# A graph layer with linear attention and two experts on one Trainium2 core: sums two steps behind, evictions ahead of a step's rows, rows five slots ahead, fewer TensorE signals

## The chip, the cores and the metric

The kernel runs on one core of a Trainium2 chip. The metric is the device time of the whole kernel in microseconds (us). The core has TensorE (matmuls; PE in the profile), VectorE (DVE), ScalarE (ACT), GpSimd (POOL) and SyncE (SP), each with its own instruction stream; they meet only through semaphores. DMA transfers are issued from the SP, ACT and POOL streams and run on 16 DMA engines of the core.

## The reference

There are 6250 rows (nodes) of 512 features and 100000 edges, sorted by their target. With `xn = layernorm(x)`:

```python
agg = segment_sum(xn[src], dst, 6250); ah = agg / max(degree, 1)
gnn = xn @ W1.T + b1 + ah @ W2.T + b2
q, k = relu(xn @ Wq.T), relu(xn @ Wk.T); v = xn @ Wv.T      # 16 heads of 32
vk = einsum("bnhc,bnhd->bhcd", pad_with_ones(v), k)         # a sum over all nodes
mix = ((q applied to vk) / its last column) @ Wp.T + bp
x2 = x + gnn + mix
xn2 = layernorm(x2); one softmax pools all nodes, and picks the 2 best of 8 experts
out = x2 + sum of the 2 experts' gelu(gelu(xn2 @ w1 + b1) @ w2 + b2) * gate
```

## The kernel before, in words

The rows are handled in T = 49 tiles of 128 rows; the last has TAIL = 106. Each float32 operand of a large product is split into a high and a low float16 part, and the product is three float16 products (`three`, L534: high by high and high by low, L538 and L539, then low by high, L543): 12 matmuls of 512 columns for a tile and a weight.

Stage 1, the k loop. One step i for each tile, in `for i in range(-1, T + 1)` of PE (L675). PE computes k(i) = xn(i) @ Wk.T into one of two banks (12 matmuls at L538, L539 and L543), and then adds tile i-1 to the four 128x512 sums of `k` against the natural rows (12 matmuls, L696 to L698; called G here). ACT evicts k(i) twice, as float32 `k32` (L969) and as float16 high part in `khl` (L971; two buffers). POOL makes the low part (L496) and the column sum `kacc` (L499), for the steps up to KP = 28; DVE does it after that (L1264, L1267). G(i-1) waits for that low part (`klo_made`).

The same loop normalizes the rows. Slot n of `normalize` (ACT L866, DVE L1110) handles several tiles at a time: ACT writes the normalized row of tile n-1 in float32 (L870) and as float16 natural row (L875), and the root of tile n's variance (L881); DVE makes the reciprocals of tile n-1 (L1115 to L1118), the low half of the natural row of tile n-2 (L1124), and tile n's statistics (L1129). `norm_slots(i)` gives a step one or two slots, in turn; LEAD = 6 slots lie ahead of the loop. Natural rows of tile t stand in the transposed store `xT` at place t + OFF, with OFF = 3, and the last NS = 3 in other buffers. `turn(t)` (ACT L915, issue L921) starts the DMA that transposes the natural rows of tile t into `xT[:, t]`, which k(t) waits for; it has to wait until G(t-3) has read what stood there. SP stores natural rows to `table` in DRAM (L387), and loads rows of x into six places (L367).

In most of the steps up to 21 a weight is also transposed (`prepare`, PE L571, the matmuls at L593, evicted by ACT and DVE), or edge numbers are. A `prepare` waits until the one two before it is evicted. `less_last` (ACT L924) subtracts a weight's last column from the others. ACT's order within a step is: `norm_slots(i)`, `prepare`, `less_last` in steps 1 and 3, the evictions of k(i), `turn(i + 2)`.

Stage 2, one time, between the loops: the sums become the attention matrix M.

Stage 3, the layers (`layer`, PE L737), one for each tile. POOL fetches neighbours' rows from `table`, 128 edges of 2 KB in a fetch (L511), 784 fetches in all, into a ring of 16 blocks, given back in groups of four. DVE writes a one-hot matrix for each group (L1187) and PE sums with it (L607, L608). PE further computes the query, the two graph weights and the attention product of a tile, with transposes of three intermediates (L749, L756, L790). Matmuls of one column against zeros (L625, L633, L662; dummies from here on) carry `oh_used`, `released` and `agg_made`. The first 16 fetches run during the k loop; the 17th waits for the first group that is given back.

Stage 4: the two chosen experts over all tiles.

## Time and profile before

| | us |
|---|---|
| median of three runs (lowest, highest) | 1652.5 (1649.96, 1655.64) |
| the profiled execution's own time | 1656.18 |
| its span, first to last instruction | 1654.4 |
| PE busy (share of the span) | 1527.6 (92%) |
| DVE busy | 1064.2 (64%) |
| POOL busy | 872.7 (53%) |
| ACT busy | 608.9 (37%) |
| mean granted TensorE clock | 0.98 |

Matmuls overlap in the records (a record is 0.38 long, and the next one starts 0.21 or 0.22 later), so PE's busy time is no sum of work; the starts tell the pace. DMA-issuing instructions are not counted as busy: an ACT that issues a transposing DMA looks idle.

### The profile page before, as it was taken

The page shows a single profiled execution, that of the slowest core. Times are in us where ns is not written, and L with a number is a line of the kernel's source. Part 1 is how long each engine was busy: PE and PEld are TensorE (multiplying, and loading weights), DVE is VectorE, ACT ScalarE, POOL GpSimd, SP SyncE. Part 2 cuts the span into 40 slices and gives each one's busy share as a digit, 9 for nine tenths or more (in the row PEclk, how much of TensorE's full clock was granted, in tenths as well). Part 3 has the DMA queues.
Part 4 walks back from the last instruction along what each step waited for, and adds up shares of the span by engine and source line. Part 5 has one row for each costly group of instructions (what it writes and reads, how often), then busy time and mean ns, then how long its engine had stood idle before and what let it go on. Part 6 is the DMA issues. An engine that isn't in the chain of part 4 may idle for free.

```text
span 1654.4 us, 29256 instructions
## 1 busy us (share of the span) xinstructions
PE 1527.6 (92%) x7546; PEld 733.7 (44%) x7547; DVE 1064.2 (64%) x2216; ACT 608.9 (37%) x997; POOL 872.7 (53%) x873
## 2 busy tenths in 40 slices
PE   5899899989999899999999999999999998999997
PEld 2444344534444444444444444444444444444443
DVE  8777522256666666666666666666666667666667
ACT  5677622112232222222222222222222234555554
POOL 3345440067777777777777777777777730000000
PEclk8999999999999999999999999999999998999998
DMA  9967672257777777777777777777777743122223
GB/s 290 226 180 177 139 161 51 64 171 226 229 231 226 223 225 220 222 229 229 224 224 227 227 225 225 230 224 222 224 227 225 227 124 121 52 101 101 101 101 114
DMA packets 165342, 308.82 MB, mean 187 GB/s; under 512 B 70378, under 2 KB 72964, under 8 KB 165036
## 3 DMA queue, kind: packets, MB, share of 16 engines
q0 software_dynamic: 62720, 205.57, 42.6%
q1 hardware_dynamic: 34912, 59.68, 11.2%
q10 hardware_dynamic: 67660, 42.96, 10.4%
q8 instruction: 24, 0.39, 0.1%
q14 instruction: 26, 0.21, 0.0%
HBM read 255.80 MB, written 39.49 MB: 178 GB/s over the span
## 4 chain that ended last, share of the span: by engine, by line
PE 40%; POOL 30%; issue 11%; DMA 4%; DVE 2%; ACT 0%; DVEq 0%; SPq 0%; ACTq 0%; POOLq 0%
POOL ring L511 30%; PE bank L538 9%; PE bank L543 9%; PE bank L539 9%; PE bank L607 4%; PE bank L608 3%; DMA ring<-table,src_col 3%; PE bank L696 1%; PE bank L698 1%; PE bank L697 1%; DVE ring L1526 1%; PE bank L550 1%; PE bank L790 1%; PE bank L749 0%; PE bank L756 0%
## 5 line engine op out<-in xcount | busy, mean ns | idle before, releaser
L511 POOL DMA_INDIRECT ring<-table,src_col x784 | 782.4, 998 | 341.4 <-issue 234.7
L607 PE MATMUL bank<-ring,onehot 128*128 x830 | 316.2, 381 | 70.5 <-issue 47.2
L608 PE MATMUL bank<-ring,onehot 128*128 x830 | 316.0, 381 | 0.0
L538 PE MATMUL bank<-wts,xT 128*128 128x512 f16 x588 | 226.1, 385 | 12.7 <-DMA xT<-xT 6.7
L539 PE MATMUL bank<-wts,xT 128*128 128x512 f16 x588 | 226.6, 385 | 0.0
L1187 DVE TENSOR_TENSOR onehot<-iota_t,dst_col 128x512 f32 x244 | 169.1, 693 | 37.7 <-DVE iota_t L1181 31.5
L607 PEld LDWEIGHTS bank<-ring,onehot 128*128 x830 | 80.7, 97 | 179.3 <-issue 102.5
L912 ACT ACTIVATE work<-bank,rd 128x512 f32<-128x512 f32 x49 | 33.7, 688 | 329.1 <-DVE rd L1198 268.0
L543 PE MATMUL bank<-wts,xT 128*128 128x512 f16 x588 | 154.4, 386 | 0.0
L539 PE MATMUL bank<-wts,work 128*128 128x512 f16 x392 | 151.1, 385 | 0.0
L538 PE MATMUL bank<-wts,work 128*128 128x512 f16 x392 | 151.0, 385 | 0.0
L608 PEld LDWEIGHTS bank<-ring,onehot 128*128 x830 | 80.7, 97 | 75.2 <-issue 0.3
L1195 DVE TENSOR_SCALAR dg<-bank 128x1 f32<-128x1 f32 x49 | 7.8, 158 | 160.6 <-PE bank L662 160.4
L543 PE MATMUL bank<-wts,work 128*128 128x512 f16 x392 | 101.8, 383 | 0.0
L496 POOL TENSOR_TENSOR work<-work 128x512 f16<-128x512 f32 x29 | 34.0, 1174 | 111.3 <-ACT work L971 111.3
L1000 ACT ACTIVATE std<-mv,epsc 128x1 f32<-128x1 f32 x49 | 14.4, 294 | 211.5 <-DVE mv L1348 211.5
L538 PEld LDWEIGHTS bank<-wts,xT 128*128 (+1 forms) x588 | 57.9, 99 | 77.2 <-DMA xT<-xT 8.1
L1062 ACT ACTIVATE work<-work 128x512 f32<-128x512 f32 x98 | 61.8, 630 | 80.2 <-DVE work L1536 79.1
L543 PEld LDWEIGHTS bank<-wts,xT 128*128 (+1 forms) x588 | 58.5, 100 | 72.5 <-issue 5.5
L539 PEld LDWEIGHTS bank<-wts,xT 128*128 (+1 forms) x588 | 58.0, 99 | 57.9 <-issue 3.2
L1536 DVE SCALAR_TENSOR_TENSOR work<-bank,mix,work 128x512 f32<-128x512 f32 x98 | 69.9, 746 | 15.4 <-PE bank L543 9.8
L1526 DVE SCALAR_TENSOR_TENSOR ring<-work,gexp,ring 128x512 f32 (+1 forms) x98 | 73.3, 748 | 8.8 <-DVE ring L1526 3.7
(277 smaller groups left out, 2636.4 us busy)
## 6 DMA issues: line engine op xcount, KB each, us to landing
ring<-table,src_col POOLq DMA_INDIRECT x784, 3.8
x_rows<-work ACTq DMA_DIRECT2D x49, 256.0 KB, 3.9
work<-in_x ACTq DMA_DIRECT2D x48, 256.0 KB
ring<-x_rows SPq DMA_DIRECT2D x12, 1024.0 KB, 5.3
out_x<-ring SPq DMA_DIRECT2D x12, 1024.0 KB
table<-xT SPq DMA_DIRECT2D x46, 256.0 KB, 2.2
ring<-in_x SPq DMA_DIRECT2D x42, 256.0 KB, 2.7
xT<-in_L_mix_qkv_weight SPq DMA_DIRECT2D x2, 1024.0 KB, 9.5
```

What stands on the lines that cost most here:

```text
L496: pool.tensor_tensor(out=khl[i % 2][:, D:2 * D], in0=k32, in1=khl[i % 2][:, 0:D], op=ALU.subtract).then_inc(s["klo_made"], 1)
L511: pool.indirect_dma_start(ring[:, n, :], None, table[:, :], bass.IndirectOffsetOnAxis(ap=ap, axis=0)).then_inc(slot_loaded[n], 16)
L538: mm(out_, wh(c), mh(c), start=first and c == 0, stop=False)
L539: mm(out_, wh(c), ml(c), start=False, stop=False)
L543: r = mm(out_, wl(c), mh(c), start=False, stop=last and c == n - 1)
L607: mm(ps_agg[:, :], w[:, k, :], rows[:, k, 0:D], start=start, stop=False, skip_group_check=True)
L608: r = mm(ps_agg[:, :], w[:, k, :], rows[:, k, D:2 * D], start=False, stop=stop, skip_group_check=True)
L912: F(ah[:, k % SLOTS, :], ps_agg[:, :], ACT.Copy, scale=rd[:]).then_inc(s["ah_made"], 1)
L1062: F(act2[:, j % 2, e], pre[:, j % 2, e], ACT.Gelu).then_inc(s["act_made"], 1)
L1187: V.tensor_tensor(onehot[:, bass.ds((q + t) % OG * U, U), :], iota_t[:, None, :].to_broadcast([P, U, P]), dst_col[:, bass.ds(q % GROUPS * ...
L1526: r = V.scalar_tensor_tensor(out=y, in0=act2[:, j % 2, e], scalar=gexp[:, e:e + 1], in1=y, op0=ALU.mult, op1=ALU.add)
L1536: V.scalar_tensor_tensor(out=pre[:, j % 2, e], in0=bank[4 + 2 * (j % 2) + e][:, :], scalar=mix[:, 4:5], in1=b2b[:, e], op0=ALU.mult, op1=A ...
```

## The change

In the k loop G runs two steps behind k(i) in place of one, and `khl` has three buffers. Natural rows stand five places ahead (OFF = 5, NS = 5), so that `turn(t)` waits for G(t-5); the buffers of the last five tiles are `ksb`, three of `work` and `awb`. ACT's order in a step is `turn(i + 2)`, `prepare`, the evictions of k(i), `norm_slots(i)`, `less_last` (now in steps 4 and 6). LEAD is 4, KP 30. POOL's two subtractions of a last column are four instructions each. The scales of Wq and of the graph weights are spread apart (steps 6 and 10). The load and the store of the last tile go as 96 and 10 rows. In the layers the dummies for `oh_used` and `agg_made` are gone: a group's last matmul signals `released` or `agg_made`, DVE's one-hots wait for `released`, and `turned_ah`/`turned_p` and `lin_made`/`turned_x2` are one signal each, `turned` and `lin_done`.

```diff
-NS = 3
+NS = 5
-OFF = 3
-LEAD = 6
+OFF = 5
+LEAD = 4
+def parts(n):
+
+    whole = n // 16 * 16
+    return [(0, n)] if whole == n else [(0, whole), (whole, n)]
...
-KP = 28
+KP = 30
...
-    n = LEAD + (3 * (i + 1) + 1) // 2
-    return range(n, min(LEAD + (3 * (i + 2) + 1) // 2, T + 2))
+    n = LEAD + 3 * (i + 1) // 2
+    return range(n, min(LEAD + 3 * (i + 2) // 2, T + 2))
...
-                    sp.dma_start(xin[0:n, t % XI, :], x[t * P:t * P + n, :]).then_inc(x_loaded[t % XI], 16)
+                    for a, b in parts(n):
+                        sp.dma_start(xin[a:b, t % XI, :], x[t * P + a:t * P + b, :]).then_inc(x_loaded[t % XI], 16)
...
-                link(pool.tensor_tensor(out=raw_w[k][:, :, 0:D - 1], in0=raw_w[k][:, :, 0:D - 1],
-                                        in1=raw_w[k][:, :, D - 1:D].to_broadcast([P, C, D - 1]), op=ALU.subtract))
+                for a in range(C):
+                    link(pool.tensor_tensor(out=raw_w[k][:, a, 0:D - 1], in0=raw_w[k][:, a, 0:D - 1],
+                                            in1=raw_w[k][:, a, D - 1:D].to_broadcast([P, D - 1]), op=ALU.subtract))
...
-                    add(0, stop=True).then_inc(s["oh_used"], 1)
+                    add(0, stop=True).then_inc(s["agg_made"], 1)
...
-                    d = mm(ps_deg[:, 0:1], zero16[:], ones16[:, 0:1], start=True, stop=True, skip_group_check=True)
...
-                d.then_inc(s["oh_used"], 1)
...
-                t = i - 1
+                t = i - 2
                 if t >= 0:
                     pe.wait_ge(s["klo_made"], t + 1)
...
-                    r.then_inc(s["turned_ah"], 1)
...
-                    r.then_inc(s["turned_p"], 1)
+                    r.then_inc(s["turned"], 1)
...
-                    r.then_inc(s["turned_x2"], 1)
+                if real(i - 1) or real(i - 2):
+                    r.then_inc(s["lin_done"], 1)
...
             for i in range(-1, T):
-                for n in norm_slots(i):
-                    normalize(n)
+                if i >= 0:
+                    turn(i + 2)
                 for kind, c in STEPS.get(i, ()):
                     prepare(done, kind, c)
                     done += 1
-                if i in (1, 3):
-                    k = {1: G1, 3: G2}[i]
+                if i >= 0:
+                    act.wait_ge(s["k_made"], i + 1)
+                    after(act, s["klo_made"], i)
+                    after(act, s["kacc_made"], i)
+                    F(k32, k_bank(i)[:, :], ACT.Relu, scale=SK).then_inc(s["k32_made"], 1)
+                    after(act, s["g_made"], i - 2)
+                    F(khl[i % 3][:, 0:D], k_bank(i)[:, :], ACT.Relu, scale=SK).then_inc(s["khi_made"], 1)
+                for n in norm_slots(i):
+                    normalize(n)
+                if i in (4, 6):
+                    k = {4: G1, 6: G2}[i]
                     less_last(raw_w[k], (w_loaded[k], 16), s["weights_ready"])
...
-                if i >= 0:
...
-                    after(act, s["g_made"], i - 1)
-                    F(khl[i % 2][:, 0:D], k_bank(i)[:, :], ACT.Relu, scale=SK).then_inc(s["khi_made"], 1)
-                    turn(i + 2)
```

Where this moves instructions is shown for two places. The first is ACT from the evictions of Wk's transposes to the start of the second step, in the kernel before: L881 ends a slot of `normalize`, L899 is a `prepare`, L969 and L971 are the evictions of k(0), L921 is `turn(2)`.

```order
L899 ACTIVATE ring<-bank 128x512 [waits steps_turned]
L870 ACTIVATE ring<-ring,nmr,rstd 128x512 [waits lo_made,nmr_made]
L875 ACTIVATE xT<-ring,nmr,rstd 128x511 [waits wk_turned]
L876 ACTIVATE xT<-unit 128x2
L881 ACTIVATE std<-mv,epsc 128x1 [waits mv_made]
L899 ACTIVATE ring<-bank 128x512 [waits steps_turned]
L969 ACTIVATE work<-bank 128x512 [waits k_made]
L971 ACTIVATE work<-bank 128x512
L921 DMA_TRANSPOSE xT<-xT 128x8x128 [waits lo_made,hi_made]
```

The same place of ACT in the changed kernel, where `prepare` is L903, the evictions are L966 and L968 and the transpose is L925.

```order
L903 ACTIVATE ring<-bank 128x512 [waits steps_turned]
L874 ACTIVATE ring<-ring,nmr,rstd 128x512 [waits lo_made,nmr_made]
L879 ACTIVATE xT<-ring,nmr,rstd 128x511
L880 ACTIVATE xT<-unit 128x2
L885 ACTIVATE std<-mv,epsc 128x1 [waits mv_made]
L925 DMA_TRANSPOSE xT<-xT 128x8x128 [waits lo_made,hi_made]
L903 ACTIVATE ring<-bank 128x512 [waits steps_turned]
L966 ACTIVATE work<-bank 128x512 [waits k_made]
L968 ACTIVATE work<-bank 128x512
```

Of the slots, that of n = 8 stood between the two `prepare` in the kernel before, and slots 4 to 7 stood ahead of the first; now slot 4 stands between them and none of 4 to 7 ahead. `turn(2)` came after the evictions of k(0), and comes now ahead of them and of the second `prepare`.

The second place is PE from k(1) on, in the kernel before: L593 is a `prepare`, L538 to L543 on bank4 are k(1), and L696 begins G(0).

```order
L593 MATMUL bank6<-ident,xT 128x128 x3
L538 MATMUL bank4<-wts,xT 128x512 [waits tile_turned1]
...
L543 MATMUL bank4<-wts,xT 128x512 x4
L696 MATMUL bank0<-work,xT 128x512 [waits klo_made]
L697 MATMUL bank0<-work,xT 128x512
```

The same place of PE in the changed kernel, where L603 is a `prepare`, L548 to L553 are k(1) on bank4 and then k(2) on bank5, and L700 begins G(0).

```order
L603 MATMUL bank6<-ident,xT 128x128 x3
L548 MATMUL bank4<-wts,xT 128x512 [waits tile_turned1]
...
L553 MATMUL bank4<-wts,xT 128x512 x4
L603 MATMUL bank7<-ident,xT 128x128 [waits w_loaded2,steps_dve,steps_act]
L603 MATMUL bank7<-ident,xT 128x128 x3
L548 MATMUL bank5<-wts,xT 128x512 [waits khi_made,k32_made,tile_turned2]
...
L553 MATMUL bank5<-wts,xT 128x512 x4
L700 MATMUL bank0<-work,xT 128x512 [waits klo_made]
```

G(0) comes after k(2) in place of k(1); every later G stands one k product further back too.

## Rows read from the trace of the kernel before

**Rows 1.** The chain that ended last, shares by line (page, part 4)

```profile
POOL ring L511 30%; PE bank L538 9%; PE bank L543 9%; PE bank L539 9%; PE bank L607 4%; PE bank L608 3%; DMA ring<-table,src_col 3%; PE bank L696 1%; PE bank L698 1%; PE bank L697 1%; DVE ring L1526 1%; PE bank L550 1%; PE bank L790 1%; PE bank L749 0%; PE bank L756 0%
```

**Rows 2.** Busy time by stretch: start:end, length, engines with instructions, clock, DMA

```profile
core 0: us, PE busy (x) PEld busy (x) DVE busy (x) ACT busy (x) POOL busy (x), PEclk, DMA share, GB/s
23.18:93.99 70.81, 56.58 (x242) 26.20 (x243) 50.75 (x116) 49.74 (x108) 23.63 (x18) 0.86 0.90 229
93.99:182.30 88.31, 86.22 (x428) 41.27 (x426) 64.63 (x162) 65.06 (x137) 43.60 (x32) 1.00 0.69 177
182.30:228.00 45.70, 39.70 (x175) 16.99 (x174) 14.35 (x39) 19.02 (x40) 21.32 (x19) 0.96 0.67 118
336.00:1341.00 1005.00, 934.20 (x4774) 457.05 (x4775) 670.02 (x1436) 288.52 (x426) 766.82 (x768) 0.99 0.76 225
```

**Rows 3.** All fetches on POOL: duration ns min/median/max, starts; what they waited for

```profile
L511 POOL DMA_INDIRECT ring<-table,src_col x784: 943/949/1461, 219.0 to 1339.1; - x196
...
  PE bank L608: 5.2, 17
```

**Rows 4.** Groups from 400 to 1300 us: PE's wait ahead of one-hot matmuls

```profile
L607 PE MATMUL bank<-ring,onehot 128*128 x735 | 279.1, 380 | 60.3 <-issue 43.6 <-SPq L396 16.6
```

**Rows 5.** POOL in order of time: the 17th fetch

```profile
336.06 0.95 POOL L511 DMA_INDIRECT ring<-table,src_col  x1 [96.92 <-PE bank L633]
```

**Rows 6.** Who PE waited for, 23 to 94 us: total, times, longest

```profile
PE bank L593 <- ACT ring L899: 8.6, 1, 8.6
...
PE bank L696 <- POOL work L496: 2.9, 1, 2.9
PE bank L538 <- DMA xT<-xT: 2.2, 1, 2.2
```

**Rows 7.** Who PE waited for, 93.99 to 321.2 us

```profile
PE bank L538 <- DMA xT<-xT: 4.4, 2, 3.6
PE bank L696 <- POOL work L496: 2.8, 6, 1.3
```

**Rows 8.** PE in order of time: the first matmuls of k(47) and k(48)

```profile
308.25 0.38 PE L538 MATMUL bank<-wts,xT 128*128 128x512 f16 x1
...
313.43 0.38 PE L538 MATMUL bank<-wts,xT 128*128 128x512 f16 x1
```

**Rows 9.** ACT in order of time: two slots, the first prepare, turn(2)

```profile
31.24 0.81 ACT L870 ACTIVATE ring<-ring,nmr,rstd 128x512 f32<-128x512 f32 x1 [0.73 <-DVE nmr L1118]
...
33.76 0.81 ACT L870 ACTIVATE ring<-ring,nmr,rstd 128x512 f32<-128x512 f32 x1 [0.73 <-DVE nmr L1118]
...
35.46 0.57 ACT L899 ACTIVATE ring<-bank 128x512 f32<-128x512 f32 x1
...
37.77 1.51 ACTq L921 DMA_TRANSPOSE xT<-xT  x1
```

**Rows 10.** Transposes issued at L921 from 30 to 60 us

```profile
DMA to landing us min/median/max: 4.7/9.0/9.3
```

**Rows 11.** The same line, 80 to 170 us: duration of the issue, ns

```profile
L921 ACTq DMA_TRANSPOSE xT<-xT x15: 1247/1249/1258, 82.4 to 164.3; - x15
```

**Rows 12.** The same line, 160 to 230 us

```profile
DMA to landing us min/median/max: 3.0/4.0/8.8
```

**Rows 13.** DMA view 182 to 190 us: busy tenths of 16 engines, 0.2 us each

```profile
DMA  5997001399991111110101111999999999999999
```

**Rows 14.** DVE and POOL in order of time, around 23 us

```profile
23.52 3.31 DVE L1124 TENSOR_TENSOR xT<-ring,xT 128x511 f16<-128x511 f32 x1
...
22.69 3.59 POOL L484 TENSOR_TENSOR xT<-xT 128x2044 f32<-128x2044 f32 x1 [3.46 <-DMA xT<-in_L_mix_qkv_weight]
```

**Rows 15.** PE in order of time: a dummy and the matmul after it

```profile
1325.22 0.17 PE L625 MATMUL bank<-ones,zero 128*128 128x1 f16 x1
1325.25 0.38 PE L538 MATMUL bank<-wts,work 128*128 128x512 f16 x1
```

**Rows 16.** DVE in order of time: what stands ahead of x2's eviction

```profile
1352.13 0.69 DVE L1332 TENSOR_TENSOR xT<-bank,xT 128x512 f16<-128x512 f32 x1 [3.29 <-ACT xT L995]
```

109 lines of the change are left out of this document (53 added, 56 removed).

## The prediction

> **What bounds the kernel now.** I read the chain of waits first. POOL's fetches hold 30% of it, k products and G most of the rest [rows 1]. Busy time by stretch then shows two regimes. From 336 to 1341 us POOL is busy 766.8 us with 768 fetches, one every 1005 / 768 = 1.309 us [rows 2], and waits for PE's release only 5.2 us [rows 3], while PE waits 60.3 us in 43 layers ahead of its one-hot matmuls, 1.4 us a layer [rows 4]. So the layers run at POOL's pace, counted from the 17th fetch, which waited 96.9 us for the first group given back at 336.06 [rows 5]. What comes before that, the k loop (23.2 to 321.2 us) and the 15 us between, is on the path: if the loop ends x earlier, the 17th fetch, the last (1339.1 [rows 3]) and the end all come x earlier.
>
> In the loop PE needs 5.18 us for a clean step [rows 8]: 49 steps are 253.8 us, of 298.0. The 44 us between are weight and edge transposes, and losses. The losses: PE waited 8.6 us for ACT's first eviction of a `prepare`, 2.9 for a low part, 2.2 for a transposing DMA [rows 6]; later 4.4 for transposes and 2.8 for low parts [rows 7]. Together 20.9. Then the clock: in the first 70.8 us its mean is 0.86, in 182 to 228 us 0.96 [rows 2]; by the shares missing that is at most 9.9 + 1.8 us, some of it while PE waited anyway. I take 7 + 1.7. The losses sum to 21 (to 94 us) and 9 (after), some 30.
>
> **The change, the first steps.** ACT reached the first `prepare` at 35.46 behind slots of 2.52 us each (31.24 to 33.76), and then turn(2) at 37.77 [rows 9]. Now no slot between 4 and 7 stands ahead of that `prepare`, which then is free at about 23, and turn(2) comes once slot 4 is done. Four slots went in 25.2 to 35.3; three fewer take away 3 x 2.52 = 7.6, and slot 4 itself waits for DVE's low half, which took 3.31 us (23.52 to 26.83) [rows 14]. I put turn(2) at 26.7. A trace row and a rule meet here. POOL's subtraction held 22.69 to 26.28, and DVE's began inside it and ended 0.55 after it [rows 14]. By the Trainium skill, SBUF — State Buffer, section "SBUF: two separate sides", a DVE instruction with two SBUF inputs and a GpSimd one exclude each other for a whole instruction; POOL's piece is now a quarter as long. By that rule turn(2) comes near 25.7, without it near 27.7: 1 us either way of the sum.
>
> Next a chain by hand. An ACT step costs turn 1.25 [rows 11], of which I expose 1.1; `prepare` and two evictions, 0.5 each; 1.75 for one slot, 1.75 + 2.52 for two. That is about 4.3 and 6.8, in turn, and 3 more for `less_last` in steps 4 and 6. Beginning at 26.7, steps 1 to 7 begin at 33.5, 37.8, 44.6, 48.9, 58.7, 63.0 and 72.8. Early transposes land in 9.0 [rows 10], later ones in 4.0 [rows 12]. So k(2) can start at 35.7, k(3) at 42.5, and k(4) to k(8) follow at PE's pace (48.1, 53.7, 60, 65.6, 71.2); k(9) needs the transpose issued at 72.8, so 77. PE still waits about 4.5 us between k(1) and k(3), and I leave 6.3 us of half clock: the ramp that the trace has, k(1), which now follows at once at the low level, and 2 us behind the pauses. Losses by then: 10.8 in place of 22. k(9) begins near 79.5 in place of 93.99, with one G fewer behind it (2.6 us, owed at the end). Gain 11.5. Bounds: no pause at all, 18; transposes that land in 9 throughout and `less_last` on the path, 5.
>
> **The rest of the loop.** G a step later takes away the 2.8 of low parts: `khl` has three buffers, and POOL's low part has a whole step more. The 3.6 us wait at 191 belongs to a transpose that took 8.8 us against a median of 4.0 [rows 12], just while the load of the 106 rows ran: one or two tenths of 16 engines busy from 184.2 to 187.0, and then all at few bytes [rows 13]. That alone would also fit mere crowding, in which case 96 and 10 rows change nothing and 3.6 + 1.7 us stay. By the Trainium skill, DMA: Bandwidth & Descriptors, section "Why a DMA increments its semaphore by 16 and not by 1", the number of engines is the largest up to 16 that divides the partitions: 2 for 106, 16 for 96. The row's one to two tenths agree with it. By the rule those 5.3 us go, by crowding they stay; the turn issued a place earlier in the step covers most of a late landing in either case, so I count them as gained. The wait of 0.8 near 225 (the rest of the 4.4 [rows 7]) goes because late turns are now issued a step ahead.
>
> What comes in its place is ACT. From 94 to 182 us it is busy 65.1 of 88.3 [rows 2], and 15 issues of 1.25 [rows 11] make that 84: 95%. PE without its waits needs about 85 there. The same slots, evictions and turns remain, only moved, so ACT and PE end close together; ACT's pair of steps (one slot, then two) adds to 11.1 by my figures and to 11.6 if one more wait of 0.5 is exposed in a pair, PE's to 11.24. I leave 2.5 us of ACT's lateness, bounds 0 and 8. Gain of this part 9 - 2.5 = 6.5, bounds 1 and 9. POOL's steps 29 and 30 delay its first 16 fetches to about 205; they take 20 us and are wanted at 316, so that costs nothing. SP's two more DMAs and DVE's added wait ahead of `ksb` lie beside PE too. Where POOL's early subtraction no longer blocks DVE, k(0) may start up to 1 us sooner; I take 0.5.
>
> **The layers.** A dummy costs PE 0.03 us: the next matmul starts 0.03 after it [rows 15]. Four or five fewer in a layer are 0.15, and go into PE's wait for fetches. Only behind the last fetches, where PE itself is the chain, are two layers' worth of them gained: 0.3. The merged signals make ACT wait for four more transposes, 0.44 us. For `lin_done` this is nothing: DVE's x2 eviction already stood behind a subtraction that waits for the last transposes (3.29 us at 1352.13 [rows 16]). For `turned` the value is needed only after the first groups and the first graph weight, some 5 us on. Both at 0; if the cover is gone, see the slower rival.
>
> **The sum.** 11.5 + 6.5 + 0.5 + 0.3 = 18.8, say 19. The profiled execution took 1656.18 (span 1654.4 and 1.8 around it), so it would be 1637.2; it lay 3.7 above the median of its runs, and from 1652.5 I get 1633.5.
>
> **The rivals.**
> First, everything late goes: PE is never held by ACT, and early transposes land in 5 us. Gain 18 + 9 + 1 = 28, so 1624.5. For it: late in the loop steps are perfectly clean [rows 8]; against: ACT at 95%.
> Second, ACT takes the place of the waits: its pair of steps takes 12.0, and early landings stay at 9. Then 5 + 1 + 1 = 7 are gained, 1645.5. For it: ACT's load [rows 2] and that DMA is busy 0.90 in the first stretch [rows 2].
> Third, no difference: what the loop gains is lost again, because POOL's fetches get longer. They range from 943 to 1461 ns with a median of 949 [rows 3], so something stretches some; a mean 0.025 us longer times 768 is 19 us. The mix of DVE's work in the layers doesn't change, which speaks against it. 1652.
> Fourth, slower: in the layers both merged signals land on the path. ACT evicts the transposed sums only after the second four transposes, DVE x2 only after the last four, and PE waits twice 0.44 in each layer. PE has 1.4 us a layer to spare [rows 4], so it decides only once this grows past that, say when DVE's late x2 in turn delays PE's next transposes and the loop of waits closes at 2.3 us a layer: 49 x (2.3 - 1.4) = 44, less 19, gives 1677. The row of 1352 speaks against it [rows 16].
>
> **How the numbers follow.** Forecast 0.60, first rival 0.10, second 0.16, third 0.06, fourth 0.05; 0.03 for something I don't see, half of it slower. The forecast's own range is 1628 to 1640. The stated range, 1624 to 1645, takes in the first two rivals nearly whole, and leaves out under 2 in 10. Runs of this kernel lie within 0.3% of one another, some 5 us, so that much counts as no change: faster is the forecast and both of the first rivals but for their edge, 0.86; same 0.07; slower 0.07.
>
> **What would show it.** In the changed profile PE's first long wait (8.6 for a `prepare`) is gone, k(9) starts near 79, and the loop ends near 303 in place of 321. PE's waits for low parts are gone; if its waits for `prepare` or for evictions from ACT come up between 94 and 182, the second rival holds. No transpose near the last load takes 8.8. The 17th fetch starts near 318, 1005 us from it to the last, and PE waits about 1.5 us a layer for fetches. A longer fetch stretch with the same count makes it the third, a PE wait for ACT or DVE within the layers the fourth. A loop that ends after 312 makes the prediction wrong.

## The result, and the profile after

The changed kernel takes 1657.5 us (median of 34 runs, 1648.6 to 1664.4) beside 1652.5 for the kernel before (34 runs, 1645.1 to 1661.4). The ratio is 1.0030, with a 95% interval of 1.0018 to 1.0042: slower by 5 us, where I had forecast 19 faster. Its profiled execution took 1654.95 (span 1652.8, clock 0.977), which happens to be a little under the profiled execution of before. One trace of each is therefore not enough here, and both kernels were profiled once more later on.

Busy time of the changed kernel by stretch (columns as in [rows 2]):

```profile
core 0: us, PE busy (x) PEld busy (x) DVE busy (x) ACT busy (x) POOL busy (x), PEclk, DMA share, GB/s
23.00:94.00 71.00, 62.99 (x284) 29.82 (x283) 46.00 (x117) 53.03 (x114) 30.32 (x27) 0.93 0.89 236
94.00:182.00 88.00, 78.94 (x365) 37.89 (x366) 51.64 (x148) 54.82 (x115) 32.37 (x27) 0.92 0.57 152
182.00:228.00 46.00, 46.00 (x215) 20.88 (x214) 20.85 (x57) 27.39 (x59) 24.96 (x22) 1.00 0.64 162
332.00:1336.00 1004.00, 931.50 (x4524) 450.97 (x4524) 670.95 (x1432) 286.91 (x422) 768.78 (x767) 0.99 0.76 224
```

Against [rows 2] the first stretch is better (clock 0.93 for 0.86), the third is full, and the second is worse: 94 to 182 us was clean before (86.2 busy in 88.3, clock 1.00) and is now 78.9 in 88.0 at 0.92. In the last line POOL is busy 768.8 us with 767 fetches, against 766.8 with 768.

Who PE waited for in the changed kernel, first 23 to 94 us, then 94 to 182 (total, times, longest):

```profile
PE bank L603 <- issue: 5.0, 2, 2.8
PE bank L548 <- DVE wts L1246: 3.8, 1, 3.8
PE bank L548 <- DMA xT<-xT: 1.7, 2, 1.2
PE bank L565 <- issue: 0.7, 1, 0.7
...
PE bank L593 <- ACT xT L976: 3.7, 1, 3.7
PE bank L603 <- issue: 3.2, 1, 3.2
PE bank L598 <- issue: 2.4, 1, 2.4
```

The 8.6 of [rows 6] is gone, and from 182 us to the loop's end there is no wait left, so [rows 7] is answered too. New are the waits ahead of L603, L593 and L598: these are `prepare`'s matmuls. (One of the two ahead of L603 before 94 us, 2.1 at 32.5, lies in the early steps, where some waiting was forecast.)

The milestones of both traces of each kernel (start of the matmul or fetch, us):

| | before | before, again | after | after, again | forecast |
|---|---|---|---|---|---|
| k(5) | 70.2 | 69.8 | 53.5 | 53.8 | 53.7 |
| k(9) | 94.0 | 93.5 | 81.6 | 80.3 | 79.5 |
| k(18) | 147.1 | 146.5 | 149.8 | 146.5 | |
| k(48) | 313.4 | 312.5 | 306.5 | 303.2 | |
| 17th fetch | 336.1 | 335.1 | 331.8 | 328.4 | 318 |
| from it to the last fetch | 1003.1 | 995.3 | 1004.3 | 1006.5 | 1005 |
| last fetch to the end | 315.3 | 316.9 | 316.8 | 316.8 | 315 |

So two things went wrong. The loop gained 12 to 13 us by k(9) and had lost all of it by k(18): from k(9) to k(18) the kernel before takes 53.1 and 53.0, the changed one 68.2 and 66.1. From k(18) to k(48) it gains again, 156.7 in both traces for 166.3 and 166.0. And in the layers the changed kernel needs 1004 to 1007 for its 768 fetches, where the kernel before takes 1003 in one trace and 995 in the other.

### The profile page after: what moved, and what is told of

The parts are those of the page before. It is cut to its first block, busy times and chain, and to the rows that moved or that the text cites. A ratio compares the mean times of both kernels' runs of the same rounds, so it can differ in the third digit from the quotient of the medians.

```text
span 1652.8 us, 28731 instructions
## 1 busy us (share of the span) xinstructions
PE 1529.5 (93%) x7304; PEld 731.5 (44%) x7305; DVE 1053.3 (64%) x2218; ACT 608.5 (37%) x997; POOL 877.0 (53%) x883
## 4 chain that ended last, share of the span: by engine, by line
PE 54%; POOL 24%; issue 10%; DMA 5%; DVE 2%; ACT 1%; DVEq 0%; SPq 0%; ACTq 0%
POOL ring L521 24%; PE bank L548 11%; PE bank L549 11%; PE bank L553 11%; PE bank L617 5%; PE bank L618 5%; DMA ring<-table,src_col 4%; PE bank L700 2%; PE bank L701 2%; PE bank L702 2%; PE bank L793 1%; DVE ring L1534 1%; PE bank L753 1%; PE bank L759 1%; PE bank L603 0%
## 5 line engine op out<-in xcount | busy, mean ns | idle before, releaser
L521 POOL DMA_INDIRECT ring<-table,src_col x784 | 786.2, 1003 | 331.1 <-issue 230.1
L617 PE MATMUL bank<-ring,onehot 128*128 x830 | 316.9, 382 | 72.8 <-issue 38.8
L548 PE MATMUL bank<-wts,xT 128*128 128x512 f16 x588 | 228.6, 389 | 8.1 <-DVE wts L1246 3.8
L1193 DVE TENSOR_TENSOR onehot<-iota_t,dst_col 128x512 f32 x244 | 169.0, 693 | 59.7 <-DVE iota_t L1187 35.7
L553 PE MATMUL bank<-wts,xT 128*128 128x512 f16 x588 | 154.3, 386 | 0.0
L548 PE MATMUL bank<-wts,work 128*128 128x512 f16 x392 | 152.8, 390 | 0.0
L553 PE MATMUL bank<-wts,work 128*128 128x512 f16 x392 | 101.8, 383 | 0.0
L548 PEld LDWEIGHTS bank<-wts,xT 128*128 (+1 forms) x588 | 58.6, 100 | 73.0 <-issue 9.5
L553 PEld LDWEIGHTS bank<-wts,xT 128*128 (+1 forms) x588 | 58.5, 100 | 72.6 <-issue 5.8
L1005 ACT ACT_TABLE_LOAD x48 | 61.6, 1283 | 72.8 <-DVE mv L1358 72.2
```

What stands on the lines that cost most here:

```text
L521: pool.indirect_dma_start(ring[:, n, :], None, table[:, :], bass.IndirectOffsetOnAxis(ap=ap, axis=0)).then_inc(slot_loaded[n], 16)
L548: mm(out_, wh(c), mh(c), start=first and c == 0, stop=False)
L553: r = mm(out_, wl(c), mh(c), start=False, stop=last and c == n - 1)
L617: mm(ps_agg[:, :], w[:, k, :], rows[:, k, 0:D], start=start, stop=False, skip_group_check=True)
L1005: F(std, mv[:, 1:2], ACT.Sqrt, bias=epsc[:], scale=1.0 / (SX * SX)).then_inc(s["std2_made"], 1)
L1193: V.tensor_tensor(onehot[:, bass.ds((q + t) % OG * U, U), :], iota_t[:, None, :].to_broadcast([P, U, P]), dst_col[:, bass.ds(q % GROUPS * ...
```

## Experiments

All kernels of this part, with the ratio to the kernel before on the same chip. "Loop" means the changed k loop, "tail" the 96 and 10 rows, "signals" the changed ones of the layers. A turn is the time from one one-hot of VectorE to the next (median). The kernels ran on different chips, on which the kernel before has medians from 1649.9 to 1656.0, so the ratios compare them and the medians do not.

| | median us | ratio, 95% | 17th fetch | 17th to last | fetches busy | turn |
|---|---|---|---|---|---|---|
| after (all three) | 1657.5 | 1.0030 (1.0018-1.0042) | 331.8 | 1004.3 | 770.0 | 0.818 |
| loop_only (loop, tail) | 1654.8 | 0.9986 (0.9971-1.0001) | 335.9 | 1003.6 | 767.6 | 0.718 |
| signals_only | 1660.4 | 1.0033 (1.0015-1.0050) | 333.4 | 1005.7 | 770.0 | 0.818 |
| tail_only | 1648.2 | 0.9950 (0.9931-0.9969) | 331.5 | 998.4 | 758.4 | 0.718 |
| slow_match | 1658.9 | 1.0057 (1.0037-1.0077) | 331.9 | 1002.7 | 766.1 | 0.814 |
| signals_lean | 1657.7 | 1.0032 (1.0015-1.0049) | 334.5 | 1002.4 | 765.2 | 0.803 |
| merge_only | 1648.4 | 0.9976 (0.9961-0.9991) | 339.3 | 993.8 | 757.4 | 0.718 |
| dve_first | 1659.8 | 1.0016 (1.0000-1.0031) | 338.2 | 1007.4 | 769.7 | 0.818 |
| old_act | 1652.5 | 1.0013 (0.9998-1.0028) | 325.7 | 1007.8 | 771.0 | 0.818 |
| loop_old_act | 1641.9 | 0.9947 (0.9930-0.9964) | 328.9 | 998.7 | 759.9 | 0.718 |
| loop_aligned | 1639.5 | 0.9931 (0.9912-0.9951) | 323.5 | 997.2 | 760.0 | 0.718 |
| stt_before | 1652.9 | 1.0007 (0.9993-1.0022) | 331.0 | 998.5 | 759.9 | 0.718 |
| stt_loop_old_act | 1643.1 | 0.9944 (0.9928-0.9959) | 329.5 | 997.7 | 764.2 | 0.718 |
| aligned_merged | 1637.2 | 0.9919 (0.9898-0.9941) | 323.6 | 996.8 | 758.7 | 0.718 |
| paced | 1672.7 | 1.0114 (1.0088-1.0140) | 325.7 | 1028.1 | 762.1 | 1.408 |

### Each part alone: loop_only, signals_only, tail_only

loop_only is the changed kernel with oh_used, turned_ah, turned_p, lin_made, turned_x2 and their dummies put back; signals_only is the kernel before with those changed; tail_only is the kernel before with `parts(n)` in the load and the store of the 106 rows and in the waits for them.

> The change to the k loop and to the fetches of the tail alone; in the layers the dummies and the separate signals of before are put back (and three signals at the very end share one with an early one, since the loop needs more of them). In the trace of the changed kernel the 17th fetch starts 4.3 us earlier than before and the last 3.1. Theory S (the layers' merged signals cost the median what the loop gains, and more): 1648, the 17th fetch at 331.8 and the last one 4 earlier than before. Theory C (the loss comes with the loop's change, by the clock behind its pauses or at the end): the same as the changed kernel, 1657, with the signals of before in place. Theory N (the 5 us between the medians are nothing but clock, from one execution to the next): both this and the next kernel within 3 us of before.

> The kernel before with the layers' signals of the changed one alone: no dummies for oh_used and agg_made, turned and lin_done merged. Theory S: 1659 to 1662 (5 us of the medians plus the 4.3 that the loop gained), and a fetch stretch of more than 1003 us from the 17th to the last. Theory C: 1652, fetch stretch 1003, and PE's wait ahead of the one-hot matmuls up by what the dummies took. My prediction had it at 0.3 us under before.

> The kernel before with the 106 rows of the tail loaded and stored as 96 and 10, and nothing else. If the 8.8 us transpose near 190 us comes from that load being narrow, no transpose there takes over 5.5 us, PE's wait of 3.6 us near 191 goes and the loop ends 3.6 to 5 us earlier: 1648. If it is crowding by any load at that place, one transpose there still takes about 8 and the time stays at 1652.

The signals alone cost 0.33%, 5.5 us: theory S had the direction right, but had added 7 to 10 us to the kernel before. (That 1660.4 lies in its range owes to the chip, where the kernel before takes 1656.0.) The tail alone gains 0.50%: a little more than my 5.3 us, and the 8.8 us transpose [rows 12] is gone with it. PE's waits from 150 to 318 us in tail_only, in full:

```profile
PE bank L704 <- POOL work L504: 2.0, 5, 0.6
```

The 3.6 us for a transpose [rows 7], which the second trace of before has again, isn't there, and the longest landing between 180 and 200 us is 3.7 (5.0 between 160 and 230). The other traces say the same: all seven of kernels that move the 106 rows in one piece have a transpose between 160 and 230 us that takes 8.7 to 9.9, and none of the eleven others has one over 6.8. That belonged to 106 rows, not to a load at that place. By the Trainium skill, DMA: Bandwidth & Descriptors, section "Why a DMA increments its semaphore by 16 and not by 1", the number of engines is the largest up to 16 that divides the partitions, so 106 partitions leave 2 and 96 leave 16. This experiment agrees with it.

But loop_only has the tail too, and gains only 0.14%. So what else is in the changed loop costs about 0.36%, some 6 us, instead of gaining 13.

### The loop: dve_first, old_act, loop_old_act, loop_aligned

What stood ahead of PE's wait at 68.2 us in the changed kernel, in order of time: PE, then DVE, then ACT.

```profile
68.21 0.74 PE L603 MATMUL bank<-ident,xT 128*128 128x128 f32 x4 [2.84 <-issue]
...
66.05 0.16 DVE L1120 RECIPROCAL rs<-std 128x1 f32<-128x1 f32 x1 [1.54 <-ACT std L885]
...
67.33 0.68 DVE L1134 BATCH_NORM_STATS2 st<-ring 128x6 f32<-128x512 f32 x1
68.05 0.18 DVE L1135 BATCH_NORM_AGGREGATE mv<-st 128x2 f32<-128x6 f32 x1
68.20 0.29 DVE L1113 TENSOR_REDUCE gmax<-bank 128x1 f32<-128x128 f32 x1
...
63.26 0.60 ACT L966 ACTIVATE work<-bank 128x512 f32<-128x512 f32 x1 [0.48 <-POOL work L509]
63.75 0.59 ACT L968 ACTIVATE work<-bank 128x512 f16<-128x512 f32 x1
64.23 0.81 ACT L874 ACTIVATE ring<-ring,nmr,rstd 128x512 f32<-128x512 f32 x1
```

Read it backwards. PE may begin a `prepare` once DVE has signalled the last but one. With one `prepare` a step that leaves a step of slack; step 6 has two (as 10, 15 and 16), so PE's in step 7 needs DVE's first of step 6. DVE gives that signal behind its slots of step 6 (L1120 to L1135; L1113 at 68.20 is what follows it, and PE starts at 68.21). These wait for ACT's slots, which now stand behind the evictions (L966, L968) of k(6). So a signal that costs VectorE nothing waits for two evictions and two slots. The waits stand at steps 7, 11, 15 and 17, in or behind the double ones; that of step 15 is for ScalarE's copies of the edges (L976). The row names "issue", since DVE itself was not busy with what was waited for.

dve_first, the order of VectorE turned round:

```
-                for n in norm_slots(i):
-                    normalize(n)
                 for kind, c in STEPS.get(i, ()):
                     prepare(done, kind, c)
                     done += 1
+                for n in norm_slots(i):
+                    normalize(n)
```

> The changed kernel with one thing moved: in each step of the k loop VectorE does its part of a prepare ahead of its norm slots, not behind them. Theory A (VectorE's part of a prepare stands behind slots that now wait for ScalarE's slots, which come after the evictions, and a step behind a double prepare has no slack): PE's waits before L603 near 68 and 97 us (3.2 and 3.5) and the 2.8 near 142 go, the one near 126 for the edge transposes (4.1) stays; with the half clock behind them 9 to 14 us, so k(18) starts near 138 in place of 149.8, and the time is 1645 to 1648. Rival: what holds PE there is ScalarE alone (its evictions of a prepare and its slots); then the same waits stay within 1 us and the time is 1657.

Half right. All of PE's waits ahead of L603 and L598 went. PE's waits for a `prepare` in dve_first, 23 to 94 and 94 to 182 us:

```profile
PE bank L565 <- DVE wts L1165: 3.9, 1, 3.9
...
PE bank L593 <- ACT xT L976: 10.7, 1, 10.7
```

But they came back at once in two others: k(9) to k(18) takes 71.7 us, more than in the changed kernel, and in the time nothing is won (1.0016 beside 1.0030, intervals that overlap). Now VectorE's `prepare` waits for ScalarE's, its slots come later, ScalarE's slots wait for them (0.48 to 0.73 us each), and the copies of the edges stand behind those. Between them ScalarE's issue of the turn is bare:

```profile
123.56 1.25 ACTq L925 DMA_TRANSPOSE xT<-xT  x1
124.91 0.69 ACT L907 ACTIVATE wts<-bank,scale 128x512 f16<-128x512 f32 x1 [1.20 <-issue]
125.50 0.59 ACT L966 ACTIVATE work<-bank 128x512 f32<-128x512 f32 x1
```

Here the `prepare` starts 0.10 after the issue is over. With the turn last in its step, as before, the evictions were already queued, and the issue ran beside them (in the trace of before one from 99.64 to 100.90 us, with evictions from 100.14 to 101.20). Hence old_act: the changed kernel with ScalarE's step in its former order, slots, `prepare`, evictions, turn; and loop_old_act, the same with the former signals.

> The changed kernel with ScalarE's order within a step of the k loop put back: norm slots, prepare, evictions, and the turn last; G two steps behind, five slots ahead, the tail in two parts and the signals stay as changed. Theory B (the order costs it: the slots behind the evictions, and a turn whose 1.25 us no longer hide behind evictions that stand in the queue ahead of it): steps 9 to 18 take 53 to 55 us as before, in place of 68; with the early gain kept k(9) starts at 82 or earlier, k(18) near 136, the loop ends near 303, and the time is 13 under the changed kernel: 1644. Rival A2 (it is the double prepares and the edge copies, in whatever order): waits ahead of L603 near the same steps stay, k(18) near 146, time within 3 us of the changed kernel.

> As the last, and with the layers' signals of before put back as well. If the two causes add, as theory B and theory R have it, this is 17 to 19 under the changed kernel and 12 to 15 under before: ratio 0.992, near 1640. If the loop's gain is lost again in the layers, the stretch from the 17th to the last fetch is over 1008 and the ratio is 0.998 or more.

In old_act k(9) to k(18) takes 58.5 us, between the 53 of before and the 68 and 66 of after; the 17th fetch comes 6.1 earlier than in the first trace of after and 2.7 than in the second, and the median falls 2.8 by the ratio (1.0013 beside 1.0030, intervals that overlap). Theory B's 13 us are not there. With the former signals the order shows clear of the noise: loop_only and loop_old_act differ in it alone, and have 0.9986 (0.9971 to 1.0001) and 0.9947 (0.9930 to 0.9964), with 66.1 and 60.1 us from k(9) to k(18). So the order is a cause, though less than all of it. The signals cost 0.66% between loop_old_act and old_act, 0.44% between loop_only and the changed kernel and 0.33% alone, which intervals of 0.2 on each hardly tell apart. Yet tail_only reaches 0.9950 by itself.

loop_aligned puts both engines in one order without giving back the early turn(2): ScalarE `prepare`, evictions, turn, slots; VectorE `prepare`, slots; turn(2) right behind slot 4, the edge copies in step 13.

> The signals of before in the layers, the tail in two parts, and the changed k loop, but with both engines' steps in one order: ScalarE prepare, evictions, turn behind them, slots; VectorE prepare, then slots; turn(2) as early as in the changed kernel, the edge copies in step 13. Theory B (it is the orders that disagree, and the turn in front): no wait ahead of L603 or for the edge copies over 1 us, k(9) near 82, k(18) 54 to 56 later, loop end near 304, time 4 to 8 under the kernel with ScalarE's old order (1641.9): 1635, ratio 0.990. Rival (ScalarE's load over the double steps is the bound, in any order): k(18) is 58 or more behind k(9), 1642.

PE's waits in loop_aligned, 23 to 94 us, then all of 94 to 182:

```profile
PE bank L548 <- DMA xT<-xT: 8.2, 4, 5.8
PE bank L548 <- DVE wts L1254: 3.7, 1, 3.7
PE bank L565 <- DVE wts L1173: 3.2, 1, 3.2
...
PE bank L548 <- DMA xT<-xT: 0.5, 1, 0.5
PE bank L598 <- DVEq L1177: 0.5, 1, 0.5
PE bank L593 <- ACT dst_col L905: 0.4, 1, 0.4
PE bank L593 <- issue: 0.3, 1, 0.3
```

Behind the ramp of 3.7 (VectorE's last part of Wk ahead of k(0), 1.7 to 4.0 in the other traces), what is left is the second scale's step (3.2) and early transposes that land late (8.2). The late ones differ from one kernel to another, in the same code: loop_only waited 6.2 for them and had k(9) at 87.9, the changed kernel 1.7 and 81.6. The 17th fetch comes at 323.5, 8 before tail_only's. The ratio, 0.9931, is 0.2% under tail_only's 0.9950, with intervals that overlap. After 94 us the waits went as theory B has it. But k(9) to k(18) takes 58.1, the rival's mark (58 or more) and 5 more than before: 3.2 of it is the wait for the second scale at 91.8, which the former kernel doesn't have, and the clock from k(9) to k(18) is 0.97 for 1.00. So spreading the two scales apart, a part of the change, costs some 3 us itself. The time, 1639.5, is 4.5 above what theory B said.

### The layers: slow_match, signals_lean, merge_only

The same place in a layer, first in the kernel before, then in the changed one: VectorE's six one-hots, and the fetches beside them.

```profile
808.55 4.31 DVE L1187 TENSOR_TENSOR onehot<-iota_t,dst_col 128x512 f32 x6 [0.64 <-DVE iota_t L1181]
...
808.66 1.40 POOL L511 DMA_INDIRECT ring<-table,src_col  x1 [0.31 <-issue]
810.37 1.16 POOL L511 DMA_INDIRECT ring<-table,src_col  x1 [0.30 <-issue]
811.83 1.13 POOL L511 DMA_INDIRECT ring<-table,src_col  x1 [0.30 <-issue]
```

```profile
802.36 4.80 DVE L1193 TENSOR_TENSOR onehot<-iota_t,dst_col 128x512 f32 x6 [0.74 <-DVE iota_t L1187]
...
802.47 1.41 POOL L521 DMA_INDIRECT ring<-table,src_col  x1 [0.30 <-issue]
804.18 1.35 POOL L521 DMA_INDIRECT ring<-table,src_col  x1 [0.31 <-issue]
805.84 1.33 POOL L521 DMA_INDIRECT ring<-table,src_col  x1 [0.30 <-issue]
```

Each one-hot takes 0.69 in both. Six of them end 0.5 later in the changed kernel, 0.1 a turn, and the second and third fetch take 1.35 and 1.33 in place of 1.16 and 1.13. The 0.1 is register work: `released` is compared with q + 1, while `oh_used` was compared with q + t + 1, and q + t is worked out for the slot anyway. slow_match changes nothing but that, in the kernel before; signals_lean is signals_only with a wait for q itself:

```
-                    dve.wait_ge(s["oh_used"], q + t + 1)
+                    dve.wait_ge(s["oh_used"], q + (t + 1))
```

> The kernel before with one thing changed: the value of VectorE's wait ahead of a one-hot is written q + (t + 1), so its registers are worked out apart and no longer shared with the slot's q + t. All signals, dummies and the k loop are those of before. In the traces so far a turn of the one-hot loop takes 0.718 us with the signals of before and 0.818 with the merged ones; the register work behind the wait takes 0.164 and 0.267. Theory R (the merged signals cost their 5 us because `released` is compared with q + 1, which shares nothing with q + t: slower turns put the one-hots where they stretch POOL's fetches more): turns of 0.82, a fetch that falls together with the last one-hot and the low half of x2 stretched by 0.36 in place of 0.18, stretch from the 17th to the last fetch 1006, ratio to before 1.003. Rival M (the merging of `turned` and `lin_done` moves the low half of x2): this kernel has none of it, so ratio 1.000 and stretch 1003 even where the turns are slower.

> The kernel with the merged signals alone (1660.4, ratio 1.0033), but with `released` begun one lower so that in the loop VectorE waits for q itself and no register is worked out for the wait. Theory R: turns of the one-hot loop at 0.72 or below, the stretched fetches back at 0.18 each, ratio to before 0.999 to 1.001. Rival M: turns of 0.72, but the ratio stays at 1.003, stretch 1005.

In slow_match this one line costs 0.57% (0.37 to 0.77). VectorE's register instructions and one-hots in the kernel before and in slow_match (ns min/median/max):

```profile
L1187 DVEq FUSED_REGOPS  x488: 65/123/223, 332.8 to 1335.4; - x163
L1187 DVE TENSOR_TENSOR onehot<-iota_t,dst_col x244: 691/693/759, 333.1 to 1335.5; 128x512 f32 x122
```

```profile
L1187 DVEq FUSED_REGOPS  x488: 65/127/282, 328.6 to 1330.8; - x163
L1187 DVE TENSOR_TENSOR onehot<-iota_t,dst_col x244: 691/692/758, 329.0 to 1331.0; 128x512 f32 x122
```

There are two register instructions in a turn. The short one stays at 0.07 us; the long one takes 0.16 or 0.17 before and 0.27 in nearly all turns of slow_match, as in the changed kernel. In these rows, which mix the two, only the maximum (223 and 282) shows it. signals_lean was meant to have no such work, but its long one takes 0.27 too and its turns 0.803: it doesn't tell theory R from its rival. merge_only does, with `turned` and `lin_done` merged and the one-hot wait left alone.

> The kernel before with only the merging of its later signals: `turned` for turned_ah and turned_p, `lin_done` for lin_made and turned_x2. oh_used, its waits and its dummies stay, so a turn of the one-hot loop keeps its 0.718 us. Rival M (the merging itself costs): ratio 1.003, the fetches beside the low half of x2 stretched by 0.36. Theory R (only the slower one-hot turns cost): ratio 0.999 to 1.001, stretched by 0.18. The kernel whose wait needs no register work of its own ran its turns at 0.80 to 0.83 all the same and cost 1.0032, so it did not tell the two apart.

Better than either expectation: 0.9976. The merging gains 0.24%, the wait costs 0.57%, and 0.9976 x 1.0057 = 1.0033 is what signals_only measured (with intervals of 0.2 on each, so an effect of that size of the dummies that are gone isn't ruled out). Fetches of the kernel before (second trace), of the changed one, of slow_match and of merge_only, from the 17th to the last (length of the stretch, busy time and number of fetches):

```profile
335.00:1331.40 996.40, 759.35 (x768) 0.99 0.77 226
```

```profile
331.70:1337.00 1005.30, 769.97 (x768) 0.99 0.76 224
```

```profile
331.80:1335.50 1003.70, 766.15 (x768) 0.99 0.76 225
```

```profile
339.30:1334.20 994.90, 757.44 (x768) 0.99 0.76 227
```

All of the difference between these four is in the fetches themselves; the pauses between them stay (median 0.305 us in every trace). The second trace of before is its better one; the first, with 1003.1 and 766.8, is no better than slow_match's, whose profiled execution, 1650.5, was the fastest of eight. So a pair of traces doesn't show it. Over all traces, the ten with turns of 0.718 need 993.8 to 1003.6 us from the 17th fetch to the last, mean 998.3; the seven with turns of 0.80 to 0.82 need 1002.4 to 1007.8, mean 1005.2: 7 us more. The two groups overlap in this sum. They don't in the part that one-hots make: beside these the fetches are longer, all together, by 22.9 to 30.0 us in the ten and by 31.2 to 38.6 in the seven (over 0.945 each). In the two traces of before it is 26.9 and 27.2; what sets these two apart is beside other instructions, 14.1 and 6.4.

### Why a fetch gets longer: stt_before, stt_loop_old_act, paced

In the kernel before, in order of time, a fetch that begins while the sum of x and bias runs (two inputs in SBUF), then one that begins while VectorE reads one input from PSUM:

```profile
803.09 0.68 DVE L1407 TENSOR_TENSOR work<-work,biasb 128x512 f32<-128x512 f32 x1
...
803.45 1.15 POOL L511 DMA_INDIRECT ring<-table,src_col  x1 [0.30 <-issue]
...
814.15 0.75 DVE L1342 SCALAR_TENSOR_TENSOR work<-bank,mix,work 128x512 f32<-128x512 f32 x1
...
814.52 0.95 POOL L511 DMA_INDIRECT ring<-table,src_col  x1 [0.31 <-issue]
```

803.45 to 803.77 are 0.32 us of the sum still to run; less 0.12 that is 0.20, and the fetch took 0.20 more than its 0.947. Over all 768 fetches of that trace, taken by the VectorE instruction that ran 0.12 us after a fetch's start and sorted by its line: beside the sum (38 fetches) the mean stretch is 0.135 and the mean time left 0.14, with 0.004 between the two on average; beside one-hots (121) it is 0.22. Beside the instructions that read PSUM or have one input (x2's second half 27, w 21, the reductions 47, the low parts 47) the stretch is 0.001 or less, with 0.2 to 0.4 left. Nor are the 20 beside the first xb (L1368), though that has two inputs in SBUF and 0.60 left (0.001). VectorE's instruction had begun only 0.02 or 0.03 us before them, and takes 0.74 or 0.75 in place of 0.69:

```profile
403.13 0.75 DVE L1368 SCALAR_TENSOR_TENSOR work<-work,awb 128x512 f32<-128x512 f32 x1
...
403.15 0.95 POOL L511 DMA_INDIRECT ring<-table,src_col  x1 [0.30 <-issue]
```

All 18 traces hold to this. In them 2967 fetches are longer by 0.03 us or more beside an instruction with two SBUF inputs, each by what was left of it less 0.12, to within 0.014 (taking 0.946 for a fetch alone). All of them began 0.045 us or more into VectorE's instruction; 570 others began at most that far into one, and none of these is longer.

The Trainium skill, SBUF — State Buffer, section "SBUF: two separate sides", says that whichever starts first, a VectorE instruction with two SBUF inputs or a GpSimd one that reads SBUF, has the shared port pair for the whole instruction. For DMAs that GpSimd issues it names only VectorE's 2-port performance modes as what holds them up. A fetch is such a DMA, and reads its row numbers in SBUF. The rows agree one way: VectorE's instruction holds the fetch up to its end, less 0.12. They don't agree the other way: 20 products by the reciprocals (L1308) that begin 0.53 us into a fetch take their usual 0.69. What a fetch does at the port no run shows.

I first took the form of the instruction for the cause, and wrote the one-hots, the product by the reciprocals and the sum as scalar_tensor_tensor (adding 0.0 or times 1.0).

> The kernel before with VectorE's one-hots, the product w3 by its reciprocals and xb written as scalar_tensor_tensor (adding 0 or times 1) in place of tensor_tensor. In the traces a fetch is stretched by 0.1 to 0.4 us only where one of these three, or the low half of x2, runs beside it; beside acc and the first xb, which are scalar_tensor_tensor of the same size with two inputs in SBUF, it takes its 0.945. Theory F (it is the form of the instruction that holds the fetch): the sum of stretches goes from 41 to under 10 us, stretch from the 17th to the last fetch 970 to 980, ratio 0.983; each of the three takes 0.05 longer. Rival (two inputs in SBUF whatever the form, and those two only lie where no fetch meets them): ratio 1.000 to 1.003.

> The same three instructions as scalar_tensor_tensor in the best kernel so far (signals of before, ScalarE's old order, the rest of the changed k loop; ratio 0.9947). Theory F: another 25 to 30 us off, 1614, ratio 0.977. Rival: 1642 to 1645.

Nothing: 1.0007, and 0.9944 beside 0.9947. The form doesn't matter, two inputs in SBUF do. Theory F is false. The first trace of before had the answer already, and I misread it: 9 fetches that begin 0.41 to 0.43 us into acc's update (L1397, a scalar_tensor_tensor) take 1.13 to 1.15.

Now the sum for one-hots that follow one another. An undisturbed fetch comes every 0.947 + 0.305 = 1.25 us. Two turns take 1.436 or 1.636. If fetches fall into step with every second one-hot, each is stretched by 1.436 - 1.25 = 0.18, or 1.636 - 1.25 = 0.38. The rows above have 1.16 and 1.13 (0.21 and 0.18), and 1.35 and 1.33 (0.40 and 0.38). The median of all fetches that begin within a one-hot is 1.13 or 1.14 in all ten traces with turns of 0.718, and 1.30 to 1.33 in the seven others. Within the rows of one-hots, 20 of 65 fetches in the first trace of before and 24 of 66 in that of the changed kernel have the next one just two turns behind (within 0.03); the others lie less regularly. paced lengthens the turns to see this from the other side, with a register load in each, in aligned_merged, the kernel with the lowest ratio (below):

```
                 with dve.Fori(a, b + 1) as q:
+                    dve.value_load(first_i[0:1, 0:1], min_val=0, max_val=GROUPS * T)
```

> The kernel with everything joined (ratio 0.9919), and in each turn of the one-hot loop VectorE first loads one number from SBUF into a register that nothing uses, only to lengthen the pause between two one-hots. What the traces say so far: a fetch that begins while a VectorE instruction with two SBUF inputs runs ends later by what is left of that instruction less 0.12 us. Behind a stretch the next fetch begins 1.13 us after that instruction's end; with turns of 0.718 it has 0.31 of a one-hot ahead of it (stretched by 0.19), with 0.818 it has 0.51 (0.39). By the same sum a turn of 1.1 to 1.4 us puts it into the pause. Theory L (this lock-step is the cost): turns of that length bring the fetches' stretches beside one-hots from 16 to under 6 us, the stretches in all from 32 to some 22, and the ratio to 0.982 to 0.987. Rival P (the one-hots then come late for TensorE, whose groups wait for them, and POOL for its releases): TensorE's waits ahead of L607 for VectorE's one-hots grow past 20 us and the ratio is over 0.992.

```profile
818.07 0.69 DVE L1202 TENSOR_TENSOR onehot<-iota_t,dst_col 128x512 f32 x1 [0.71 <-issue]
819.48 0.69 DVE L1202 TENSOR_TENSOR onehot<-iota_t,dst_col 128x512 f32 x1 [0.71 <-PE bank L635]
...
818.49 1.10 POOL L521 DMA_INDIRECT ring<-table,src_col  x1 [0.30 <-issue]
819.89 1.10 POOL L521 DMA_INDIRECT ring<-table,src_col  x1 [0.30 <-issue]
```

Turns are 1.41, and fetches take 1.10: 1.10 + 0.305 is a turn again, as 1.41 - 1.25 = 0.16 has it. So the lock-step is there, and my expectation misread it: a fetch's period settles on the next multiple of a turn above 1.25, and 1.41 is no better than 1.436. The stretches in all are 36.3 us for 32.9 in aligned_merged, where I had some 22. The 31 us from the 17th fetch to the last are lost elsewhere, and POOL's waits for PE are up by 30 (from 11 to 42). Rival P had this right (the ratio is over 0.992), though not its place: PE's waits ahead of the one-hot matmuls for one-hots are 10.6, not over 20. VectorE is late with x2's second half, and PE waits for it in 45 layers.

```profile
PE bank L548 <- DVE work L1361: 57.8, 45, 1.9
```

### All gains in one kernel, and both kernels once more

> The aligned k loop and the tail in two parts (ratio 0.9931), with `turned` and `lin_done` merged as well, and oh_used with its dummies and its q + t + 1 kept. If the three parts measured alone add (tail 0.995, merging 0.9976, aligned loop against the tail alone 0.998), the ratio is 0.9907, near 1637, with one-hot turns of 0.718. If merging only helped by where it put VectorE in that one kernel, the ratio stays at 0.993.

0.9919 (0.9898 to 0.9941), 1637.2 us: faster than the kernel before and the changed one, and the lowest ratio here, with an interval that overlaps that of loop_aligned. It lies between the two expectations, so the gains add only in part, or as well as intervals of 0.2% let one see.

> The kernel before, profiled once more, to see how far one execution lies from another: its first trace had the 17th fetch at 336.1 and 1003.1 us from there to the last. If differences of 4 us between traces mean something, both come within 2 us again; if not, the k loop's end and the stretch move by 4 or more, and only medians may be compared.

> The changed kernel, profiled once more. First trace: 17th fetch 331.8, 1004.3 from there to the last, waits of 3.2 and 3.5 ahead of L603, 4.1 for the edge copies. The orders of ScalarE and VectorE make these waits, so they should come again at the same steps within 0.5 us each; what may move is the stretch behind, and the early steps by when the transposes land.

The first fits neither of its cases: before's loop came again within 1.0 us, but its layers took 7.8 us less in the second trace. The sum by which its fetches exceed 0.945 us is 33.6, beside 41.1 in the trace on which the prediction rests and 44.2 and 44.6 in the two of after. The second was right: after's waits came again within 0.01 (3.2, 3.6, 4.1 and 2.8 us between two starts of PE, at the same steps), while its loop ended 3.4 earlier. A loop's end moves by 3 and the layers by 8 between two executions of one kernel, and in the seven traces of kernels whose k loop and tail are those of before, the 17th fetch starts anywhere from 331.0 to 339.3 (mean 334.5). Most of that arises before k(9): from k(9) to k(18) all seven take 53.0 or 53.1. Only medians over many runs can tell 5 us.

## Why the prediction was wrong

**The early part of the loop** was right. turn(2) went at 25.8 (I had 26.7, and 25.7 by the rule on SBUF's two sides; DVE's low half, 3.31 us in [rows 14], took 1.51, so the rule was the better guide), k(2) at 34.4 (35.7), k(3) at 41.7 (42.5), k(5) at 53.5 (53.7), k(9) at 81.6 and 80.3 (79.5). Part of that is luck: k(7) and k(8) came 3.1 and 4.8 late by the wait at step 7, and k(9), which was to wait for its transpose, did not. Nor is it firm: the same loop with late transposes had k(9) at 87.9. The sums here are loose, too: the losses before 94 us were 21 in one place and 22 in another, and 94.0 less 79.5 less 2.6 is 11.9, not 11.5. k(0) came 0.25 earlier, for 0.5.

**The tail and the low parts** were right: 5.3 us forecast, 8 measured alone (0.9950, 5 to 11), and no wait for a low part is left. From k(18) to k(48) the change gains 9.5 us, 6.4 of which tail_only has alone (159.8).

**ScalarE's lateness**, "I leave 2.5 us", is the first step that failed. From k(9) to k(18) the loop lost 15 and 13 us (68.2 and 66.1 for 53.1 and 53.0). The new waits are 2.8 + 0.7 + 0.4 before 94 us and 3.7 + 3.2 + 2.4 after, 13.2 in all, and the clock from 94 to 182 us is 0.92 for 1.00, which is up to 7 more. I had added up each engine's work over a pair of steps and found ScalarE and PE level. That was no bound, for no engine was full: ScalarE waited for k, VectorE for ScalarE, PE for VectorE. The bound was the way round from an eviction over two slots to VectorE's `prepare` and PE's next one, in a step with two `prepare`s. I had all its parts and never walked it; loop_aligned, which shortens it, has these waits gone from 94 to 182 and takes 58.1 us from k(9) to k(18). Of the 5 that are left 3.2 are the wait at the second scale's own step, which my sum didn't have. My own mark for being wrong, an end of the loop after 312, was met (316.7, and 313.3 in the second trace). The second rival had the engine right, though not the way round over VectorE; the 7 us that it left as gain were still too many.

**The layers**, "both at 0", is the second. The two merged signals cost nothing, and even gain 0.24%. What I didn't look at is the third edit in the same hunk, the wait on `released` with q + 1: I counted semaphores and matmuls, and no register instruction. It costs 0.57% by itself (slow_match), about 9 us. The third rival had this, longer fetches, and I dismissed it since VectorE's work stays the same. It does; what changed is when each piece of it runs beside a fetch, and the fetches beside one-hots are longer by 36.5 and 38.6 us in all in place of 26.9 and 27.2. And the ground for it was in [rows 3]: fetches from 943 to 1461 ns ask for a reason before one counts on them.

**The dummies** went into PE's wait, as said (61.6 us ahead of the one-hot matmuls for the 60.3 of [rows 4]), and behind the last fetch nothing was gained (316.8 for 315.3 and 316.9).

Together: 5.5 us earlier at the 17th fetch (mean of two traces each) in place of 18.5, and 7 more for the fetches in place of 0. That makes 1.5 slower by the traces, 5 by the medians, a difference within what one execution differs from the next. With all traces of the same two loops, seven of before's (mean 334.5) and three of the changed (331.8, 328.4, 335.9), the loop gains 2.5, and the sum is 4.5 slower.

The aligned loop is 8 us ahead of tail_only at the 17th fetch in its trace and only some 3 in the median. An estimate from the traces says why: tail_only's had a late start, with k(18) at 149.0, where the seven traces of before's loop have 145.4 in the mean; with that, its 159.8 to k(48) and 22.7 more it comes to 327.9, beside 324.3 in the mean of the three traces with the aligned loop. Not tried was one scale step fewer, which would need ScalarE's large copies back in the early steps.

## What to carry to other kernels

Where several engines hand work round in a circle, compare the order in which each does it, and walk the circle once for the fullest step; a sum of each engine's work says nothing when none is full. A wait inside a short loop has a price in register instructions, and that can retime what runs beside it: write its value with what is worked out already. Before you read a cause from two traces, see how far two traces of one kernel lie apart. Look up what makes a fetch's length scatter before you take its mean for constant.

## What was unexpected of the hardware

- A fetch of POOL that begins 0.05 us or more into a VectorE instruction with two SBUF inputs ends later by what is left of that less 0.12 us (2967 fetches in 18 traces, within 0.014); the form (tensor_tensor or scalar_tensor_tensor) makes no difference. One that begins earlier is not longer, and does not hold VectorE up for over 0.08.
- A row of such instructions draws POOL into its beat: with turns of 0.718, 0.818 and 1.41 us, the rows have fetches of 1.13 and 1.16, 1.33 and 1.35, and 1.10 us.
- 0.1 us of register work in each of 244 turns, 24 us on an engine that is a third idle, costs 9 us of the whole (slow_match, 0.57%).
- A transposing DMA's issue of 1.25 us on ScalarE ran beside evictions that stood in the queue ahead of it (99.64 us in the trace of before), and left ScalarE idle for 1.20 where none did (123.56 us in dve_first).
